# Cross-attention decoder layer: softmax shift and masked value in one 504-column product, with a new ring order and a wider copy of the turned maximum

## What was changed

- The masked value and the scores of a half round stand side by side in PSUM: with `g` = 0 the masked value comes first (columns 0 to 55, scores from 56), with `g` = 1 it comes last (448 to 503). One product per pair of heads now writes shift and masked value, 504 columns, where there were one of 56 and one of 448; with `g` = 2 it stays at 448.
- `mT` grows to hold, per half of the heads, the 56 columns of the full value, four copies of the 112 shift columns with the masked rows set to zero, and 56 columns more of the full value. ScalarE writes it with two copies (448 and 112 columns) in place of one (112 columns).
- The ring of units is counted through all bodies, in place of anew in each of them; `FIN` goes from 6 to 8; `inverse` and `divide` stand together ahead of the unit of that half round; residual, statistics and `apply` move to later places in the body.
- `mask` is taken one half round after its exponential and after that half round's maxima; its `memset` is gone. VectorE's loop is written out; GpSimd's `deviation` stands later.

```diff
-FIN = 6
+FIN = 8
...
-    units = []
-    for par in range(2):
-        for h in range(HR):
-            if (par, h) == (0, FIN):
-                units.append((par, h, "f"))
-            units += [(par, h, 0), (par, h, 1)]
+    units = [(-1, 1, h, j) for h in range(LEAD, HR) for j in range(PG)]
+    for i in range(GR):
+        for par in range(2):
+            for h in range(HR):
+                if (par, h) == (0, FIN) and i > 0:
+                    units.append((i, par, h, "f"))
+                if (i, par) != (NB, 1) or h < LEAD:
+                    units += [(i, par, h, 0), (i, par, h, 1)]
+    units.append((GR, 0, FIN, "f"))
     return units
 
 
 UNITS = ring()
+PLACE = {unit: n for n, unit in enumerate(UNITS)}
...
-        mT = sb("mT", [P, KD, PR], F32R)
-        sel = sb("sel32", [P, KT], F32R)
+        mT = sb("mT", [P, KD, RG * PR + 2 * T], F32R)
+        only = sb("shift_rows", [P, 1])
         sel_low = sb("sel_masked", [P, KT], F32R)
         one = sb("ident_rounded", [PR, PR], F32R)
-        seen = sb("seen", [P, 1])
...
-        EC = RG * PR
+
+        def scores_at(g):
+            return T if g == 0 else 0
+
+        def masked_at(g):
+            return 0 if g == 0 else RG * PR
...
                     widen(i, 1, range(PIECES))
-                    if not first:
-                        deviation(i - 1)
                     split(i, 2)
                     if not last:
                         pool.wait_ge(s_ma, i * 4 * HR + 2 * HR)
@@ -641,6 +648,9 @@
                     if not last:
                         pool.wait_ge(s_pv, i * 2 * HR + HR)
                         widen(i + 1, 0, range(PIECES))
+                    if not first:
+                        deviation(i - 1)
...
-                def bank_free(i, unit, first=False, begun=0):
-
-                    n = UNITS.index(unit)
-                    m, back = n - RING1, 0
-                    if first and m >= 0 and UNITS[m][2] == "f":
-                        m -= RING1
-                    if m < 0:
-                        m, back = max(p for p in range(len(UNITS)) if p % RING1 == n % RING1), 1
-                    if back == 0 and m < begun:
-                        return UB + n % RING1
...
+                    o = scores_at(g)
                     for t in tiles:
                         for j in range(PG):
                             rows = slice(32 * (PG * rr + j), 32 * (PG * rr + j) + 32)
                             at = (g * 4 + t) * KT
                             nc.tensor.matmul(
-                                ps[0:KT, 2 * (h % 2) + j, t * PR:(t + 1) * PR], cT[rows, par, k, at:at + KT],
+                                ps[0:KT, 2 * (h % 2) + j, o + t * PR:o + (t + 1) * PR], cT[rows, par, k, at:at + KT],
...
-                        pe.wait_ge(s_mT, i * 4 + par * 2 + k + 1)
+                        pe.wait_ge(s_mT, 2 * (i * 4 + par * 2 + k + 1))
                     for j in range(PG):
                         rows = slice(32 * (PG * rr + j), 32 * (PG * rr + j) + 32)
-                        if g < 2:
-
-                            nc.tensor.matmul(ps[0:KT, 2 * (h % 2) + j, EC:EC + T], sel_low[rows, :],
-                                             mT[rows, k, g * T:(g + 1) * T], start=False, stop=True,
-                                             skip_group_check=True)
-                        nc.tensor.matmul(ps[0:KT, 2 * (h % 2) + j, 0:RG * PR], sel[rows, :],
-                                         mT[rows, k:k + 1, :].to_broadcast([32, RG, PR]), start=False, stop=True,
-                                         skip_group_check=True).then_inc(s_ma, 1)
+                        lo, n = (0 if g == 0 else T), RG * PR + (T if g < 2 else 0)
+                        nc.tensor.matmul(ps[0:KT, 2 * (h % 2) + j, 0:n], sel_low[rows, :], mT[rows, k, lo:lo + n],
+                                         start=False, stop=True, skip_group_check=True).then_inc(s_ma, 1)
...
-                    if i is NB:
-                        dve.wait_ge(s_tm, i * 8 + par * 4 + h // NU)
-                    nc.vector.memset(seen[:], 0.0)
                     lo, hi = CONST["last_keys"]
                     for p in range(2):
                         last = nc.vector.copy_predicated(
                             pT[64:KT, h % 6, :, (RG - 1) * PR + p * T:(RG - 1) * PR + (p + 1) * T],
                             cst[64:KT, lo:lo + T].bitcast(I32).unsqueeze(1).to_broadcast([KT - 64, 2, T]),
-                            pT[64:KT, (h - 2 + p) % 6, :, EC:EC + T])
+                            pT[64:KT, (h - 2 + p) % 6, :, masked_at(p):masked_at(p) + T])
...
-                FINAL = {(FIN, 0): inverse, (FIN, 1): divide, (FIN + 1, 0): residual, (FIN + 1, 1): stats,
-                         (FIN + 2, 0): aggregate, (FIN + 2, 1): variance, (FIN + 4, 0): apply}
-
                 def body(i, first, last_body):
                     for par in range(2):
                         for h in range(HR):
                             scored = not (last_body and par == 1 and h >= LEAD)
-                            for j in range(PG):
-                                if j == 0 and half_round(h)[2] == NU - 1:
-                                    if h >= NU:
-                                        mask(i, par, h - NU)
-                                    elif not (first and par == 0):
-                                        mask(i - 1 + par, 1 - par, HR + h - NU)
-                                if scored:
-                                    maximum(i, par, h, j)
-                                if j == 0:
-                                    if h == LEAD:
-                                        largest(i, 2 * par + 1)
-                                    if h == LEAD + HR // 2 and not (last_body and par == 1):
-                                        largest(i, 2 * par + 2)
-                                if par == 0 and not first and (h, j) in FINAL:
-                                    FINAL[h, j](i - 1)
+                            if (par, h) == (0, FIN) and not first:
+                                inverse(i - 1)
+                                divide(i - 1)
+                            if scored:
+                                maximum(i, par, h, 0)
+                            if h == LEAD:
+                                largest(i, 2 * par + 1)
+                            if h == LEAD + HR // 2 and not (last_body and par == 1):
+                                largest(i, 2 * par + 2)
+                            if scored:
+                                maximum(i, par, h, 1)
+                            if h % NU == 0:
+                                if h > 0:
+                                    mask(i, par, h - 1)
+                                elif not (first and par == 0):
+                                    mask(i - 1 + par, 1 - par, HR - 1)
+                            if not first:
+                                if (par, h) == (0, 10):
+                                    residual(i - 1)
+                                if (par, h) == (1, 1):
+                                    stats(i - 1)
+                                if (par, h) == (1, 4):
+                                    aggregate(i - 1)
+                                    variance(i - 1)
+                                if (par, h) == (1, 10):
+                                    apply(i - 1)
 
                 for h in range(LEAD, HR):
                     for j in range(PG):
                         maximum(-1, 1, h, j)
                         if h == LEAD + HR // 2 and j == 0:
                             largest(0, 0)
-                body(0, True, False)
-                with dve.Fori(1, NB) as i:
-                    body(i, False, False)
-                body(NB, False, True)
+                for i in range(GR):
+                    body(i, i == 0, i == NB)
                 mask(NB, 1, HR - 1)
...
-                    nc.scalar.activation(mT[:, k, :], ps[:, O, MC:MC + PR], ACT.Copy).then_inc(s_mT, 1)
+                    nc.scalar.activation(mT[:, k, T:T + RG * PR].rearrange("p (r n) -> p r n", r=RG),
+                                         ps[:, O:O + 1, MC:MC + PR].to_broadcast([P, RG, PR]), ACT.Copy,
+                                         scale=only[:, 0:1]).then_inc(s_mT, 1)
+                    nc.scalar.activation(mT[:, k, :].rearrange("p (e n) -> p e n", n=T)[:, ::2 * RG + 1, :],
+                                         ps[:, O, MC:MC + PR].rearrange("p (e n) -> p e n", e=2),
+                                         ACT.Copy).then_inc(s_mT, 1)
```

More of the change, by code:

```diff
@@ L46 @@
 for _name, _width in (("ident", P), ("head", HB), ("head2", 2), ("causal", T), ("tail", TAIL), ("last_keys", PR),
-                      ("row_start", 1), ("sel", 1), ("sel_low", 1), ("cos", D), ("sin", D), ("pick0", P), ("pick_step", P),
+                      ("row_start", 1), ("shift_rows", 1), ("sel_low", 1), ("cos", D), ("sin", D), ("pick0", P), ("pick_step", P),
```

(54 more changed lines are left out.)

## The program it belongs to

```python
x = _layernorm(x + self_attention(x))
# cross-attention: q = x (32, 56, 256), k = v = ctx (32, 1500, 256)
scores = einsum('bhqd,bhkd->bhqk', qh, kh) / sqrt(16)
causal = ki <= qi + (1500 - 56)
scores = where(causal, scores, -10000.0)
attn = softmax(scores, axis=-1)
x = _layernorm(x + einsum('bhqk,bhkd->bhqd', attn, vh))
x = _layernorm(x + feed_forward(x))
```

## The kernel as it stood

| what | before |
|---|---|
| median of three runs | 1342.45 us |
| profiled execution, its own time | 1345.8 us |
| its span | 1344.0 us |
| TensorE busy | 1201.8 us (89%) |
| VectorE busy | 829.1 us (62%) |
| ScalarE busy | 508.2 us (38%) |
| 300 to 900 us: TensorE busy per 100 us | 95.7 to 96.6 |
| 300 to 900 us: VectorE, ScalarE busy per 100 us | 76 to 77, 49 |
| 500 to 900 us: one exponential of 1008, of 896 columns | 1010 ns, 917 ns |
| granted TensorE clock, 300 to 1000 us | 1.00 |

### Its profile

How to read it: one execution, slowest core, us unless ns; L and a number is a source line. 1 busy time by engine, 2 the same in 40 slices (tenths; PEclk the granted TensorE clock), 3 DMA queues, 4 the chain that set the end, 5 groups by cost and what they waited for, 6 DMA issues and landing times. The chain is left out here.

```text
span 1344.0 us, 54670 instructions
## 1 busy us (share of the span) xinstructions
PE 1201.8 (89%) x23644; PEld 878.0 (65%) x23644; DVE 829.1 (62%) x2247; ACT 508.2 (38%) x716; POOL 398.1 (30%) x840
## 2 busy tenths in 40 slices
PE   6666666999999999999999999999989799999997
PEld 2344442877878878778877877878878455555544
DVE  1577764877777777777777777777763221423223
ACT  2233230544544545444545444544434221212110
POOL 0554523312222322312321321321310133433433
PEclk9677875999999999999999999999999799999999
DMA  8300000443443344444344444444460000000000
GB/s 231 111 1 0 0 0 2 123 128 116 125 140 121 122 133 126 122 129 122 122 133 125 124 127 128 129 118 133 132 159 4 1 0 1 7 8 2 13 5 24
DMA packets 72128, 112.47 MB, mean 84 GB/s; under 512 B 8828, under 2 KB 62332, under 8 KB 71932
## 3 DMA queue, kind: packets, MB, share of 16 engines
q1 hardware_dynamic: 71932, 109.39, 27.5%
HBM read 107.55 MB, written 1.84 MB: 81 GB/s over the span
## 5 line engine op out<-in xcount | busy, mean ns | idle before, releaser
L814 DVE TENSOR_REDUCE mx<-ps 112x1 f32<-112x500 f32 (+1 forms) x768 | 489.6, 653 | 194.9 <-PE ps L691 190.9
L932 ACT ACTIVATE probsT<-ps 125x1008 f32<-125x1008 f32 (+1 forms) x384 | 376.1, 979 | 414.3 <-PE ps L737 414.2
L691 PE MATMUL ps<-ctxT,qbd 32*112 32x500 f32 x1536 | 471.2, 640 | 33.5 <-DVE mx L816 13.0
L720 PE MATMUL ps<-qbd,ctxT 32*125 32x112 f32 x6144 | 446.7, 282 | 0.0
L720 PEld LDWEIGHTS ps<-qbd,ctxT 32*125 32x125 f32 x6144 | 374.1, 185 | 1.0
L757 PE MATMUL ps<-probsT,ctx_ones 125*32 125x56 f32 x12288 | 234.9, 216 | 9.8 <-issue 9.8
L757 PEld LDWEIGHTS ps<-probsT,ctx_ones 125*32 125x32 f32 x12288 | 176.4, 110 | 93.8 <-issue 93.6
L691 PEld LDWEIGHTS ps<-ctxT,qbd 32*112 32x112 f32 x1536 | 137.5, 174 | 85.3 <-DVE mx L816 27.4
L737 PE MATMUL ps<-mT,sel 32*125 32x448 f32 x768 | 173.6, 444 | 0.0
L1365 DVE TENSOR_TENSOR gated<-silu,ps 128x448 f32<-128x448 f32 x48 | 29.7, 618 | 181.0 <-ACT silu L1271 181.0
L609 POOL TENSOR_TENSOR nm_split<-nm,unit 112x4 fp32r<-112x4 f32 x64 | 13.2, 206 | 389.4 <-DVE nm L825 387.8
(11 more groups left out here) (136 smaller groups left out, 1161.6 us busy)
## 6 DMA issues: line engine op xcount, KB each, us to landing
ctxT<-in_ctxT SPq DMA_DIRECT2D x64, 750.0 KB, 8.0
ctxN<-in_ctx SPq DMA_DIRECT2D x32, 1500.0 KB
xT<-in_xT SPq DMA_DIRECT2D x1, 1792.0 KB, 9.6
X<-in_x SPq DMA_DIRECT2D x2, 896.0 KB
out<-out_rows SPq DMA_DIRECT2D x32, 56.0 KB
w<-in_w13T SPq DMA_DIRECT2D x1, 1536.0 KB, 7.1
b<-in_b13T SPq DMA_DIRECT2D x8, 96.0 KB, 7.0
w<-in_w2T SPq DMA_DIRECT2D x1, 768.0 KB, 8.7
```

What stands on the lines that cost most here:

```text
L691: nc.tensor.matmul(ps[0:PR, bank, 0:UN], qbd[rows, npar, k, :, :].rearrange("p h n -> p (h n)"), cT[rows, npar, k, u * UN:(u + 1) * UN], s ...
L720: nc.tensor.matmul(ps[0:KT, 2 * (h % 2) + j, t * PR:(t + 1) * PR], cT[rows, par, k, at:at + KT], qbd[rows, par, k, :, :].rearrange("p h n ...
L814: nc.vector.reduce_max(mx[:, p, u:u + 1], ps[0:PR, bank, 0:free], AX.X).then_inc(s_mx, 1)
L932: nc.scalar.activation(pT[:, h % 6, :, 0:cols], ps[0:KT, bank:bank + 2, 0:cols], ACT.Exp).then_inc(s_ex, 1)
```

## On the chip

New time over old: 0.9705, so faster.

The kernel after takes 1304.18 us (median of four runs, 1300.99 to 1305.72) against 1343.61 us before: ratio 0.9705, interval (95%) 0.9674 to 0.9737, so 39 us less. (A fourth run of before has moved its median from 1342.45 us.) The profiled execution of after took 1305.72 us, its span is 1303.9 us.

What follows compares the result with a forecast made beforehand. The prediction took TensorE to set the pace, busy 96 of every 100 us. Its sum was 1342.5 - 16 (products) - 22 (ring and divide waits) + 4 (longer copies) = 1308.5 us; it predicted 1309 us, range 1299 to 1325.

Steps and rivals of the forecast that it cites:

- The merged product: Products of each half round: merging saves about 0.06 us in each of 256 half rounds, 16 us.
- The wider copy: ScalarE's copies of the turned maximum: TensorE waits between nothing and 0.15 us, 64 times, taken as 4 us.
- The ring: TensorE's waits for the divide and a maximum: both go, 1.5 us per body, 22 us over 15 bodies.
- two waits: TensorE in 13 bodies: 10.9 us for the divide behind two maxima, 8.8 us for a maximum at a body's first unit.
- the term of the waits: TensorE's waits for divide and maximum: 22 us saved over 15 bodies.

## Looking back

### Why the sum of the prediction came out near, and which of its terms missed

**Main cause.** TensorE sets the pace, and before the change it waited for VectorE several times in each body of two batches. The new ring, VectorE's new order and its loop written out took those waits away: with them alone, products as before, the kernel took 1309.7 us, ratio 0.973 (0.970 to 0.976), 36 of the 39 us. The merged product with its wider copy alone gave 1332.2 us, ratio 0.989, 14 us. Put on top of the ring it gives little, 0.43 us per body by the trace. Alone it had its copies on TensorE's path at two of the four turned maxima of a body, on the new ring at all four; and one more step, into the fifth half round of the second batch, grew by 0.2 us when the products were merged there.

In what follows a step is the distance from one half round's shift product to the next's, as a median over 13 bodies.

**The merged product.** The prediction took 0.06 us from each of 256 half rounds, 16 us. Where masked value and shift were two products, the step from one to the next fell from 1.92 to 1.84 us, 0.08 in each of the 256, some 20 us. The mechanism was right and the term slightly small: it priced the 56 added columns at 0.05 us by the pace of 448, and they cost 0.03 (0.41 us against 0.38 for two products).

**The wider copy.** This step failed in its size. It said that the copies end about when the shift wants them and cost 4 us in all. With one 112-column copy in their place the kernel took 1293.8 us, ratio 0.960, about 14 us under the kernel after; the steps behind the four turned maxima of a body fell by 0.66 us, 10.6 us in 16 bodies. The two copies ended 0.79 us after their start and not 0.73. The copy of 448 columns took 0.63 us and not the 0.54 worked out from the exponentials' slope; a scale that comes from a tile accounts for this, since a 112-column copy took 0.35 us with it and 0.26 without. What was misread is when the shift wants the copy. The prediction had 1.0 us after the half round's start, which is the start of the 448-column product; the 56-column product ahead of it reads the turned maximum too and starts after 0.90 us (660.82 against 659.92 us), and so does the merged product when nothing holds it up. TensorE in the kernel before:

```profile
660.82 0.27 PE L734 MATMUL ps<-mT,sel_masked 32*125 32x56 f32 x2
660.93 0.45 PE L737 MATMUL ps<-mT,sel 32*125 32x448 f32 x2
```

In the kernel after, the second copy ends at 626.11 us and the shift starts at 626.15. At three of the four turned maxima of a body the shift starts 1.08 to 1.10 us after its half round, 0.18 to 0.20 us late.

**The ring.** The prediction blamed two waits, of 0.8 and 0.68 us per body, 22 us, and put them down to a divide behind two maxima and to a first unit that takes the bank of the unit just ahead. Both causes are real; the second is not the whole of its wait. With the divide alone moved ahead in VectorE's old order, the step into the next half round fell from 2.58 to 1.84 us and the time from 1319.6 to 1312.4 (ratios 0.981 and 0.976, whose intervals overlap, so it is the step that shows it). With the ring alone started anew in the kernel after, the step at the body's start rose from 2.24 to 2.59 us, and the kernel took 1309.1 us, ratio 0.974 against 0.9705. That is 0.35 us per body, 5 us in all, on top of 0.18 us of the longer copies that the bank's wait then hides; without those the step is 2.06 us, so the bank makes 0.53 us. With the products alone changed, where the mask still stands ahead of the last maxima of a body and VectorE runs in its loop, the step is 2.81, 0.22 us more: there VectorE's last maximum ends 0.2 us later against TensorE's products.

**What it left out.** The waits were read from the matmuls' rows, and matmuls overlap. The weight loads' rows of the same trace hold 17.0 us of waits for a maximum in 26 times, where the matmuls' have 8.8 in 13. The missing 13 are at the ninth half round, where residual, statistics and mask stood together: the step there fell from 2.50 to 1.92 us with the new order, 0.58 us per body or 9 us. Three more steps per body fell by 0.1 us each, 5 us. Those belong to VectorE's loop, which the prediction did not price: with the products alone changed such a step is 1.94 us in the bodies of the loop and 1.84 in the last body, which is written out and has the same memset, and VectorE starts its next maximum 0.33 and 0.22 us behind the same product of TensorE. So the term of the waits should have been 36 and not 22.

**What was given back.** The step into the fifth half round of the second batch grew from 1.81 to 2.11 us, 4 us in all; with VectorE's old order it is 1.84. What holds it up, by the trace, is the mask at its new place and not aggregate and variance, which stand there too. The mask's two copies take 0.90 us at this place, while GpSimd copies, and 0.47 to 0.52 elsewhere; behind them the maxima run from 646.17 to 647.43 us, a weight load waits 0.19 us for the first of them until 646.90, and aggregate starts only at 647.47. The first body has no aggregate and no variance, and its step is 2.05 us. And time in which TensorE stands still in the middle of its value products and no wait is shown, the surplus of the mean over the median steps, was 0.6 us per body before and 1.1 in the profile after. It lay between 0.6 and 1.1 in the other runs, so it is put down to nothing here.

**The sum.** Per body, medians: product -1.28, body's start -0.74, divide -0.90, ninth half round -0.58, three small steps -0.31, copies +0.66, fifth half round +0.27 to +0.30, turned result at its new place +0.06, together -2.8 us of 49.3, or 42 us over 15 bodies; between the first and the last shift product the two profiles differ by 38 us, since the surplus of standing time was larger after. The predicted 34 us came near the 39 measured partly by luck: against the forecast the waits gave 14 us more and the product 4 more, while the copies cost 7 more and the fifth half round 4. The range held, and TensorE as the pacing engine, the direction and the two named waits were right.

**What stays open.** Why VectorE starts later in its loop is not shown. Nor is the surplus of standing time explained, or the 0.22 us at the body's start split between the mask's place and the loop. The mask's new place was not undone by itself, and GpSimd's `deviation` was moved only together with VectorE's order.

### What to carry to other kernels

Where one engine paces and its instructions overlap, read the distance between two like instructions, one period against the next, and the waits of its weight loads; the idle time of its matmuls misses waits shorter than the overlap. Count a ring of buffers through the loop, so that a period that is no multiple of the ring (49 units on 3 banks here) does not put two neighbours on one bank. A widening copy that feeds the pacing engine is priced with its own operands, and against the first instruction of that engine that reads it. Where the first and last bodies of a loop are written out, one trace compares the two forms.

### What the runs showed of the hardware

A copy on ScalarE whose scale is a tile of one value per partition took 0.35 us for 112 columns where one without took 0.26.

Two masked copies of VectorE took 0.90 us while GpSimd copied, and 0.48 us while it was idle. This is so in every body: at this place the pair takes 0.89 us (median of 16), at the seven other places of a body 0.47 to 0.52. VectorE and GpSimd in the kernel after, first at this place:

```profile
645.24 0.90 DVE L832 COPY_PREDICATED probsT<-cst,probsT 61x112 f32<-61x112 int32 x2
```

```profile
645.17 0.24 POOL L630 TENSOR_TENSOR ctx_ones<-ctxN,unit 125x32 f32<-125x32 f32 x1
645.36 0.64 POOL L632 COPY ctx_ones<-ctxN 125x480 f32<-125x480 f32 x1
```

and VectorE in the same body with GpSimd idle:

```profile
633.84 0.48 DVE L832 COPY_PREDICATED probsT<-cst,probsT 61x112 f32<-61x112 int32 x2
```

The Trainium skill, page "GPSIMD Engine Reference", section "1. Specifications", says that GpSimd's way to SBUF is shared with VectorE and that instructions of VectorE with two SBUF inputs contend for it. The masked copy reads mask and values from SBUF, and the trace agrees, with 0.90 us against 0.48. This is how GpSimd's widening reaches TensorE, since the late maxima behind the 0.90 us are those of the step of 2.11 us:

```profile
646.17 1.26 DVE L813 TENSOR_REDUCE mx<-ps 112x1 f32<-112x500 f32 x2
...
646.90 0.17 PEld L695 LDWEIGHTS ps<-ctxT,qbd 32*112 32x112 f32 x1 [0.19 <-DVE mx L813]
...
647.47 0.18 DVE L863 BATCH_NORM_AGGREGATE mv<-st 128x2 f32<-128x6 f32 x1
```
